# Second attention: the softmax sums of batch 1 are inverted in the last head group, and its last context is stored in two halves

**Profiler page.** The page is one execution under the profiler, slowest core; times in us unless marked ns, Lnnn a source line. Parts: engine busy times, 40 slices in busy tenths (PEclk is TensorE's granted clock), DMA queues, the critical chain, the costliest instruction groups (busy, mean ns, idle before and its releaser), DMA issues. The chain is left out here.

```text
span 1359.3 us, 18268 instructions
## 1 busy us (share of the span) xinstructions
PE 1241.9 (91%) x5944; PEld 858.2 (63%) x5944; DVE 812.7 (60%) x1732; ACT 589.4 (43%) x1091; POOL 472.0 (35%) x335
## 2 busy tenths in 40 slices
PE   6999999999999999999998968898998478999887
PEld 5866888888888788888886512322332146778665
DVE  6477754444444344444456767777775556888565
ACT  2322543333333333333334425776777253433453
POOL 3101355555555455555563231111111134322000
PEclk9999989999999999999999969999999888999899
DMA  4000344443331544433320450232310301110001
GB/s 153 28 34 1 91 130 113 113 108 108 108 108 54 145 110 112 112 114 108 110 70 23 146 166 10 77 80 75 74 19 17 87 0 47 33 49 24 1 15 47
DMA packets 49308, 102.67 MB, mean 76 GB/s; under 512 B 8660, under 2 KB 21716, under 8 KB 49244
## 3 DMA queue, kind: packets, MB, share of 16 engines
q1 hardware_dynamic: 49244, 101.87, 26.7%
HBM read 88.52 MB, written 8.93 MB: 72 GB/s over the span
## 5 line engine op out<-in xcount | busy, mean ns | idle before, releaser
L475 DVE TENSOR_TENSOR q_t<-q_t,ps 128x512 f32<-128x512 f32 x132 | 90.7, 687 | 229.6 <-ACT q_t L416 227.1
L1564 DVE CUSTOM_DVE_ANT_0 masked<-ps,causal 128x128 f32<-128x128 f32 (+7 forms) x256 | 184.4, 756 | 54.6 <-PE ps L1385 53.9
L531 POOL TENSOR_TENSOR wqkv<-q_t,v_tok 128x512 f32<-128x512 f32 x132 | 200.1, 1530 | 28.2 <-DVE q_t L475 17.4
L521 POOL TENSOR_TENSOR d_w_lo<-raw,d_w_hi 128x768 fp32r<-128x768 f32 x66 | 122.4, 1855 | 240.2 <-ACT d_w_hi L389 240.2
L467 DVE TENSOR_TENSOR wqkv_lo<-wqkv,wqkv_hi 128x512 fp32r<-128x512 f32 x132 | 154.5, 1171 | 66.8 <-ACT wqkv_hi L395 66.8
L311 PE MATMUL ps<-h_hi,d_w_hi 128*128 128x512 f32 x528 | 166.7, 396 | 3.3 <-POOL d_w_lo L521 1.5
L311 PE MATMUL ps<-h_lo,d_w_hi 128*128 128x512 f32 x528 | 166.1, 395 | 0.0
L311 PE MATMUL ps<-h_hi,d_w_lo 128*128 128x512 f32 x528 | 165.9, 394 | 0.0
L1544 ACT ACTIVATE xn<-ps 128x512 f32<-128x512 f32 (+3 forms) x256 | 117.3, 512 | 58.3 <-PE ps L1405 56.5
L389 ACT CAST d_w_hi<-raw 128x768 fp32r<-128x768 f32 x66 | 55.0, 833 | 195.0 <-PE ps L324 192.9
L311 PEld LDWEIGHTS ps<-h_hi,d_w_hi 128*128 128x128 f32 x528 | 98.7, 188 | 27.3 <-POOL d_w_lo L521 3.4
(11 more groups left out here) (252 smaller groups left out, 2116.0 us busy)
## 6 DMA issues: line engine op xcount, KB each, us to landing
v_tok<-router_weights_t SPq DMA_DIRECT2D x132, 256.0 KB, 3.9
raw<-in_moe SPq DMA_DIRECT2D x66, 384.0 KB, 4.2
qk<-qk_parts SPq DMA_DIRECT2D x72, 128.0 KB, 2.7
qk_parts<-parts SPq DMA_DIRECT2D x16, 384.0 KB, 2.7
raw<-in_mlp SPq DMA_DIRECT2D x16, 384.0 KB, 3.2
h_t<-qk_parts SPq DMA_DIRECT2D x24, 128.0 KB, 2.7
x_tok<-in_x SPq DMA_DIRECT2D x4, 512.0 KB, 8.4
h_hi<-raw SPq DMA_DIRECT2D x32, 64.0 KB, 2.3
```

The source lines that it names most:

```text
L475: nc.vector.tensor_tensor(prod[:, s % 3, :], sg[:, s % 3, :], ps[:, 2 * (s % 2) + 1, :], ALU.mult).then_inc(s_t, 1)
L521: nc.gpsimd.tensor_tensor(w_lo[:, slot, :], raw[:, slot, :], w_hi[:, slot, :].bitcast(F32), ALU.subtract).then_inc(s_wlo, 1)
L531: nc.gpsimd.tensor_tensor(inter[:, s % 3, :], prod[:, s % 3, :], wbc[:, s // 2, (s % 2) * GW:(s % 2 + 1) * GW], ALU.mult).then_inc(s_int, 1)
L1564: nc.vector.tensor_tensor_reduce(masked[:, at % 2, 0:k], ps[:, bank:bank + 2, :].rearrange("p a n -> p (a n)")[:, 0:k], causal[:, SEQ - k: ...
```

**Old kernel.**

- time, median of 3 runs: 1364.78 us (1362.02 to 1366.36)
- the profiled execution: 1361.05 us, span 1359.3 us
- TensorE, matmul: 1241.9 us busy, 91% of the span
- VectorE: 812.7 us, 60%
- ScalarE: 589.4 us, 43%
- GpSimd: 472.0 us, 35%
- DMA, mean: 76 GB/s

**Reference program.**

```python
def _L1_attn_ref(x, W_query, W_key, W_value, W_out, b_out):
    ...
    attn = jax.nn.softmax(scores / jnp.sqrt(jnp.float32(HEAD_DIM)), axis=-1)
    ctx = jnp.einsum('bhqk,bhkd->bhqd', attn, v)
    ctx = ctx.transpose(0, 2, 1, 3).reshape(b, n, D_OUT)
    return ctx @ W_out + b_out
...
h = _layernorm(x, axis=-1) * (1 + ca) + sa
x = x + ga * _L1_attn_ref(h, L1_attn_W_query, ...)
h = _layernorm(x, axis=-1) * (1 + cb) + sb
x = x + gb * _L1_ffn_ref(h, ...)
```

**Patch.** The last group's stores (v = 7) become two sets of eight, one for each half of 512 queries, with a semaphore for each half. The first set is issued in the attention block as soon as that half's context has been copied, the second at the start of the next block's SyncE queue. VectorE normalises three of batch 1's four pairs (g, k) at the end of the attention block: k = 0 of groups 2 and 3, then k = 1 of group 2. The last pair, k = 1 of group 3, stays in the next block, and now follows the layer norm's rows of group 0, where both k of group 3 stood ahead of them. TensorE waits for `s_cn` only at group 3.

```diff
--- before.py
+++ after.py
@@ -1181,14 +1181,26 @@
         KR = 6 * HD
         KM = KR + 3
         STORED = 16 * 2 * HQ
-
-        def normed(g, link):
+        s_last = [sem("f_last0"), sem("f_last1")]
+        cx = raw[:, :, :].rearrange("p q n -> p (q n)")[:, 0:2 * SEQ].rearrange("p (a n) -> p a n", a=2)
+
+        def store_last(sp, half):
+
+            v, b, cols = NV - 1, BATCH - 1, slice(half * GW, (half + 1) * GW)
+            for h in range(HQ):
+                u = (v * HQ + h) % HEADS
+                at = slice((u % TB) * HD, (u % TB + 1) * HD)
+                for dst, r in ((cxt, 32 * h), (zb, 32 * h + HD)):
+                    sp.dma_start(dst[at, u // TB, b * SEQ + half * GW:b * SEQ + (half + 1) * GW].bitcast(F32),
+                                 cx[r:r + HD, v % 2, cols]).then_inc(s_last[half], 16)
+
+        def normed(g, link, halves=range(KC)):
 
             cols = slice(g * GW, (g + 1) * GW)
-            for k in range(KC):
+            for k in halves:
                 last = nc.vector.reciprocal(h_t[:, k, cols], zb[:, k, cols].bitcast(F32))
             link(last)
-            for k in range(KC):
+            for k in halves:
                 last = nc.vector.tensor_tensor(h_t[:, k, cols], cxt[:, k, cols].bitcast(F32), h_t[:, k, cols],
                                                ALU.mult)
             return last
@@ -1265,7 +1277,6 @@
                 hrest = sb(st, "hrest", [P, HQ * TB])
                 masked = sb(st, "masked", [P, 2, SEQ])
 
-                cx = raw[:, :, :].rearrange("p q n -> p (q n)")[:, 0:2 * SEQ].rearrange("p (a n) -> p a n", a=2)
                 s_si, s_mx, s_dch, s_mp, s_rows, s_st, s_exp, s_av, s_cx, s_fill, s_msk = [sem(f"f_{n}") for n in
                     ("s", "mx", "dve", "mp", "rows", "st", "exp", "av", "cx", "fill", "msk")]
                 s_cst = [sem("f_cst0"), sem("f_cst1")]
@@ -1335,7 +1346,8 @@
                                 store(v - 1)
                             if v + 1 < NV:
                                 rows(v + 1)
-                        store(NV - 1)
+                        sp.wait_ge(s_cx, 2 * NV - 1)
+                        store_last(sp, 0)
 
                     @block.gpsimd
                     def _(pool):
@@ -1614,6 +1626,13 @@
                         link = chain("f_norm", dve)
                         for g in range(GB):
                             normed(g, link)
+                        for i in range(2):
+                            dve.wait_ge(s_cst[i], STORED * (NV // 2 - 1))
+                        for g in range(GB, NG):
+                            normed(g, link, (0,))
+                        dve.wait_ge(s_cst[0], STORED * (NV // 2))
+                        dve.wait_ge(s_last[0], STORED)
+                        normed(GB, link, (1,))
 
 
         with ExitStack() as keep:
@@ -1648,14 +1667,14 @@
                     with nc.Block() as block:
                         @block.sync
                         def _(sp):
+                            store_last(sp, 1)
                             sp.dma_start(wq[:, :, :], a["wq_r"].rearrange("(k p) n -> p k n", p=P)).then_inc(s_w, 16)
                             for half in range(2):
                                 sp.dma_start(keys[half * 64:(half + 1) * 64, :, :],
                                              a["keys"].rearrange("t d k -> d t k")).then_inc(s_w, 16)
                             sp.dma_start(de[:, :, :], a["de_t"].rearrange("(k p) e -> p k e", p=P)).then_inc(s_emb, 16)
                             sp.dma_start(ue[:, :, :], a["ue"].rearrange("(e p) h -> p e h", p=P)).then_inc(s_emb, 16)
-                            for i in range(2):
-                                sp.wait_ge(s_cst[i], STORED * (NV // 2))
+                            sp.wait_ge(s_last[1], STORED)
                             for q in range(3):
                                 sp.dma_start(raw[:, q, :], a["mlp"][q * P:(q + 1) * P, :]).then_inc(raw_in_mlp[q], 16)
                             sp.wait_ge(s_emb, 32)
@@ -1697,9 +1716,6 @@
                             dve.wait_ge(s_wo, 32)
                             nc.vector.tensor_tensor(bg[:, :, :], modc[:, 1, GATE_A * KC:(GATE_A + 1) * KC, :],
                                                     bc(bo[:, :], 2, BATCH), ALU.mult).then_inc(s_bg, 1)
-                            for i in range(2):
-                                dve.wait_ge(s_cst[i], STORED * (NV // 2))
-                            normed(GB, link).then_inc(s_cn, 1)
                             for g in range(NG):
                                 for i in range(2):
                                     dve.wait_ge(s_tr, 2 * g + i + 1)
@@ -1710,9 +1726,10 @@
                                     last.then_inc(s_add, 1)
                                 dve.wait_ge(s_add, 2 * g + 2)
                                 ln_stats(g, link)
+                                ln_rows(dve, g, s_ln, 3)
                                 if g == 0:
-                                    normed(GB + 1, link).then_inc(s_cn, 1)
-                                ln_rows(dve, g, s_ln, 3)
+                                    dve.wait_ge(s_last[1], STORED)
+                                    normed(GB + 1, link, (1,)).then_inc(s_cn, 1)
                             for n in range(TB // 2, TB, 2):
                                 dve.wait_ge(s_r, n + 1)
                                 nc.vector.tensor_copy(rt[:, 2 * n:2 * n + 2, :, :], score_banks(n)).then_inc(s_red, 1)
@@ -1741,8 +1758,8 @@
                             pe.wait_ge(s_wo, 32)
                             for g in range(NG + 2):
                                 if g < NG:
-                                    if g >= GB:
-                                        pe.wait_ge(s_cn, g - GB + 1)
+                                    if g == GB + 1:
+                                        pe.wait_ge(s_cn, 1)
                                     if g:
                                         pe.wait_ge(s_gate, g)
                                     for m in range(KC):
```

**Estimate beforehand.** A chain of single engines, not TensorE's work, sets the time around the change; 5.0, 2.3 and 6.6 us saved, less part of some 1 us, taken as 13.3 us off: 1351.5 us, 8 in 10 between 1347.5 and 1355.5.

**Outcome.** The kernel now needs 1.3% less time.

The changed kernel took 1345.46 us (median of 4 runs, 1344.37 to 1345.75) against 1364.28 us before (1362.02 to 1366.36) in the same set of runs: ratio 0.9865, 95% interval 0.9847 to 0.9884. Timed once more, with more executions of both, the same two kernels gave 1347.47 us (1345.83 to 1348.74) against 1363.15 us (1359.59 to 1365.01): ratio 0.9886, interval 0.9869 to 0.9903, so 15.7 us. Gains in this text are differences of medians; the ratios are worked out otherwise and can differ from them by up to 1 us. The traces of the two kernels differ by 15.5 us: 1.0 us of that lies ahead of ScalarE's last context copy, 14.9 us between this copy and VectorE's first copy of routing scores, and behind it the changed kernel took 0.4 us longer.

A forecast was written before the change was run, and what follows sets the result against it.

The forecast's parts named there:

- what GpSimd's work gives back: Behind the last pair's delay of the next addition: GpSimd's later work hides part of that some 1 us; no size stated.
- The earlier block start: End of the attention block: the next block can start at 1062.1, behind ScalarE's end at 1061.5, saving 5.0 us.
- The clock: First output projection: with a gap of 1.3 us, not 6.3, TensorE should stay at 2.4 GHz, saving 2.3 us.
- the pair between statistics and rows: VectorE, layer norm of group 0: 7.8 us of normalising go, less 1.1 us for GpSimd's power: 6.6 us saved.
- The last pair, put behind the rows: VectorE behind group 0's rows: its 4.0 us delay the next addition some 1 us more than the transposes before it do.
- The strongest path to a slower kernel: Attention block's end: GpSimd's last five mask selections each wait for a 3.3 us reciprocal, 16.5 us, giving 1368 us; slower: 0.02.

**Why the prediction was right in direction and too small.**

The forecast was 1351.5 us, 13.3 us less than before, give or take 4 us. The direction, the mechanism and each large term held. Two terms of the sum failed: that normalising batch 1 also held the first addition was left out (0.87 us), and what GpSimd's work gives back was put too low (by 0.65 us). The range had too little room for the scatter of the executions, which is the larger part of the miss and of which the cause stays open. The measured gain was 18.8 us in the first timing (1345.46 us) and 15.7 us in a second with more executions (1347.47 us, at the lower end of the forecast's range, 1347.5). The main cause of the gain: an exposed chain of single engines between two blocks became 14.9 us shorter (from the last context copy to the first copy of routing scores, 63.77 to 48.84 us), because the last eight stores no longer hold the end of the attention block and three quarters of batch 1's normalising left the chain. Neither move brings it alone: with only the stores moved the kernel was 5.7 us faster than before, with only the normalising moved 9.4 us.

Term by term, from the traces:

- The earlier block start was put at 5.0 us, and was 5.33. The block no longer ends behind the last eight stores' issue, some 0.6 us each, but 0.3 us after ScalarE's last copy; the forecast allowed 0.6 us there.
- The clock was put at 2.3 us, and gave 2.2: the first projection took 3.67 us instead of 5.88. Before, TensorE idled for 6.3 us ahead of it with a granted clock of 0.81 over that gap and 0.62 over the projection, means of the two levels 1.00 and 0.50. With the gap left as it was and TensorE kept busy in it by 24 products that nobody reads, the clock stayed at 1.00, 2.4 GHz, and the projection took 3.67 us though the block started as late as before; the same kernel without these products took 5.57 us for it, at 0.66. The Trainium skill, "TensorE: Matmul & The Clock Gate", section "What's actually happening", says that "the default state is throttled, and activity releases the throttle"; this run agrees.
- The step that failed first was one left out: normalising group 2 also held the first addition. The forecast counted 6.6 us for the pair between statistics and rows, which was right (6.57 us), but nothing for the pair ahead of the first addition. Before, that addition began at 1076.14, when the product ended, 1.56 us after the transposes' start; now it begins 0.70 us after it. That is some 0.87 us. It also shows in the kernel with only the stores moved: there VectorE normalised until 1068.6 us, and 1.1 us of the 7.5 us that the earlier, faster projection had won were lost at the addition.
- The last pair, put behind the rows, was to cost 1 us at the addition of group 1, and cost 0.99. With it put back ahead of the rows that addition came 1.8 us later and the kernel took 1349.2 instead of 1347.5 us.
- The second term that was mis-sized: what GpSimd's later work gives back was put, by the sum, at 0.4 us, and was 1.05. Before, VectorE's small addition of eps for group 1 took 1.02 us beside GpSimd's subtraction, and ended with it (1095.87 and 1095.84); now it comes after that subtraction, and takes 0.17 us; the other 0.2 us is the addition of group 1 itself, 1.28 us instead of 1.48. With the last pair put back ahead of the rows, the addition of eps again ran beside the subtraction and took 0.95 us. GpSimd's timeline of the kernel before:

```profile
1093.49 2.35 POOL L164 TENSOR_TENSOR h_lo<-h_t,h_hi 128x1024 fp32r<-128x1024 f32 x1 [12.92 <-ACT h_hi L155]
```

The Trainium skill, "SBUF — State Buffer", section "Who interferes with whom", says that VectorE in a 2-port mode contends with GpSimd, and that the one that comes second is held for the whole instruction; the two ends, 0.03 us apart, agree. Whether this small addition runs in such a mode, no trace shows.

These are 14.9 us (5.33 + 2.21 + 0.87 + 6.57 - 0.99 + 1.05, less 0.11 by the scores): 1.6 us more than forecast, of which the hold of the first addition is 0.87, GpSimd's work 0.65 and the block start 0.33. The strongest path to a slower kernel, that GpSimd's mask selections wait for the reciprocals that now run beside them, did not come. GpSimd's timeline of the changed kernel, beside the reciprocal at 1053.66 and the product at 1057.05:

```profile
1055.28 0.64 POOL L1370 TENSOR_SCALAR_AFFINE_SELECT xn<-xn 128x512 f32<-128x512 f32 x1 [1.34 <-ACT xn L1556]
1057.04 0.63 POOL L1370 TENSOR_SCALAR_AFFINE_SELECT xn<-xn 128x512 f32<-128x512 f32 x1 [1.13 <-ACT xn L1556]
1058.68 0.63 POOL L1370 TENSOR_SCALAR_AFFINE_SELECT rzb<-rzb 128x512 f32<-128x512 f32 x1 [1.01 <-ACT rzb L1556]
```

They take 0.63 to 0.64 us, as before; the one at 1055.28 ran wholly beside the reciprocal. It was the product that took longer, 1.17 us instead of 0.69, and it ended at 1058.2, ahead of ScalarE's last copy. (With only the normalising moved it was the other way round there: the selection beside the product took 1.05 us, the product 0.69.)

The gain was missed by 5.5 us. Of the rest, 0.8 us lie between the 14.9 us of the stretch and the second timing's 15.7 us, and 3.1 us between the two timings of the same two kernels (15.7 and 18.8 us). The range, 4 us to either side, was too narrow for that: the three first timed executions of the kernel before alone lay 4.3 us apart. The scatter is not in the changed stretch, as far as traces show: it took 63.77 and 63.73 us in two executions of the kernel before, and 48.84 and 48.54 us in two of the changed one, while the last context copy, which the work moved ahead of it does not delay, came anywhere from 1059.5 to 1062.4 us in the eight traces. The two traced executions of the changed kernel show it best: they took 1345.55 and 1347.18 us, 1.63 us apart, and the copy came at 1059.86 and 1061.43 us, 1.57 us apart. These 1.57 us arise at the start of the program, with TensorE's clock: over the first 50 us its granted clock was 1.00 in the first of the two traces and 0.97 in the second, and the same pair of products took 0.63 us at 33.66 us in the one and 1.05 us at 34.32 us in the other. ScalarE's same instruction began 0.6 us later in the second ahead of these products (26.61 against 26.06 us) and 2.1 us later behind them (37.80 against 35.67 us); later stages gave 0.6 us back. What makes the clock fall there in one execution and not in the other stays open, as does what the longest executions of the kernel before lose: none of those was traced. Their mean granted clock is lower, 0.958 in the longest (1368.01 us) against 0.968 in the shortest (1358.26 us). Why all four executions of the changed kernel in the first timing were shorter than all five in the second also stays open; their mean clocks, 0.969 to 0.972 in both, don't tell. By the traces, the first timing's 18.8 us are some 15 us of the change and a rest that did not come again.

**What to carry to other kernels.**

Where a block ends with a row of DMA issues, the engine that issues them can hold all others: move what the next block doesn't need at once behind the boundary, and look at what the wait does to TensorE's clock. When a chain of engines sets the time, walk it to the end and ask at every step what the engine was doing when its input came: an instruction without a recorded wait may itself have been late. And a forecast's range must hold the scatter of the executions as well as the doubt of the sum.

**What the runs showed of the hardware.**

- A reciprocal of 128 x 512 f32 took VectorE 3.35 us, the product of the same size 0.69 us: inverting the sums is nearly five sixths of the normalising.
- The clock can also fall behind a short wait, and does not always do so. Behind the same wait of 2.08 us for the rows of group 0, the two groups of transposes and the projection took 1.48, 1.91 and 4.10 us in the changed kernel (1.15, 1.92 and 4.43 us in its second trace), with a granted clock of 0.84 from 1072.63 to 1083.3, and 1.09, 1.04 and 3.60 us in the run in which TensorE had been kept busy ahead of the block. It cost nothing there: the addition of group 1 waits for VectorE's last pair, and came 5.28 and 5.29 us behind the rows.
